# Four-layer graph network: a new order of operations on three engines in the third layer's edge pass

## The chip, the cores and the metric

The kernel runs on one core of a Trainium2 chip. The metric is the device time of one execution in microseconds (us), smaller is better; the time given for a kernel is the median of its runs. A core has five engines, each with its own instruction list that it works through in order: TensorE (PE in the profile, its weight loads PEld), VectorE (DVE), ScalarE (ACT), GpSimd (POOL) and SyncE (SP). They wait for each other through semaphores, counters that one instruction raises and another waits for.

## What is computed

12500 nodes with 64 features and 212500 edges, sorted by destination, go through four graph layers, each with a layer norm ahead of it and a residual add behind it. The change touches the third (`_L2_gnn_ref`, the layers being numbered from 0), and there the pass over the edges:

```python
def _L2_gnn_ref(nodes, edges, senders, receivers, Wq, bq, W0, b0, g0, beta0, W1, b1, g1, beta1, Wf, bf):
    ...
    x = jnp.concatenate([nodes[snd], nodes[rcv], edg], axis=-1)
    q = x @ Wq + bq
    h = _layer_norm(jax.nn.relu(x @ W0 + b0), g0, beta0)
    h = _layer_norm(jax.nn.relu(h @ W1 + b1), g1, beta1)
    logits = jax.nn.relu(h @ Wf + bf)
    m = jax.ops.segment_max(logits, rcv, num_segments=n)
    e = jnp.exp(logits - m[rcv])
    denom = jax.ops.segment_sum(e, rcv, num_segments=n)
    w = e / denom[rcv]
    out = jax.ops.segment_sum(q * w, rcv, num_segments=n)
    return jnp.reshape(jax.nn.leaky_relu(out), (out.shape[0], -1))
```

So each edge needs a small two-layer network on the sender's row, the receiver's row and the edge's 16 attributes, then a softmax over all edges of one receiver, then a weighted sum.

## The kernel before

The program is a row of stages, one block each: ranking of the edges, the softmax layer, the two passes of the second layer, the nodes' part of the third layer, its edge pass (`mlp_edges`), the fourth layer. The edge pass takes the sorted edges in 440 groups of G = 4 windows of 128 edges, each window belonging to one block of 128 nodes. All edges of a window lie on the 128 partitions.

Every engine works through the pass in turns, one for each group. A turn of an engine is a list of steps, and each step has a lag: in turn t the step with lag 3 works on group t - 3. The list handed to `mlp_pipelined` is thus the order of the work on that engine, written by hand, and nothing else reorders it. Ten turns (R2) form one pass of a hardware loop, between a few turns written out ahead of it and behind it. A step first waits for what it needs (`after(engine, semaphore, value)`); all steps behind it in the list wait along. SyncE loads the edge records (`win`), up to ten groups ahead; GpSimd gathers the senders' rows (`rows`), two windows ahead of and two behind its only other step, the first guess of an inverse square root (line 1087).

The steps of a turn t that matter here, with their lines:

- TensorE: `load_blocks` reads the numbers of four node blocks into registers (86); `sums` of group t-9 (1292) multiplies exponentials by rows; `peaks_of_edges` of t-8 (1282) carries each node's running maximum to its edges, by one-column products; `add_rows` of t-1 (1260, 1262) adds attribute and receiver terms; `mlp_turn1` of t-4 (1116) transposes; `turn_one_hots` of t (1253, 1254); `mlp_first` of t-2 (1040); `turn_logits` of t-7 (1275); `turn_rows` of t-1 (1020); `mlp_second` of t-4 (1135).
- ScalarE: `mlp_copy0` of t-2 (1030); `mlp_square1` of t-5 (1146, 1147), which waits for VectorE's logits; `mask_logits` of t-7 (1216); `mlp_copy1` of t-4 (1126), which waits for `mlp_turn1` and feeds `mlp_second`; `copy_one_hots` of t (1207, 1208); `mlp_square0` of t-2 (1050); `exp_logits` of t-8 (1225), four exponentials that wait for the negated peaks; `exp_peaks` of t-8 (1232).
- VectorE: `one_hots` of t (1320, `lo`, and 1325, four masks); `mlp_sums0` of t-3 and `mlp_sums1` of t-6 (1056, 1062, sums of squares); the variances of both (1080); `add_gathered` of t-1 (1335, 1336), which waits for `add_rows`; `minus_peaks_of_edges` of t-8 (1356), which waits for `peaks_of_edges`; `add_sums` of t-9 (1364, four accumulations); the Newton steps (1095 to 1097); `mlp_t` (1105) of t-3; `mlp_logit` (1154, 1156) of t-6; `peaks` of t-7 (1341 the maxima of transposed logits, 1346 the running maximum, 1349, 1351).

The waits of the peak products and of their reader are these:

```python
def peaks_of_edges(g):
    after(pe, s.now_done, g.c + 1, alone=True)
    after(pe, s.nme_done, g.c, alone=True)
...
def minus_peaks_of_edges(g):
    after(v, s.me_done, g.c + 1)
    after(v, s.ph_done, g.c - 1)
```

Of the kernel before, what the change touches and what calls it, by code (L numbers as in the profile page):

```python
# [74 lines left out]
def after(eng, sem, value, alone=False):  # L75


    if not (isinstance(value, int) and value <= 0):
        eng.wait_ge(sem, value)
        if alone:  # L80
            eng.nop(nofuse=True)
# [56 lines left out]
def mlp_pipelined(eng, z, stages):  # L138

    in_turns(eng, z.NG, z.NG, lambda at: 2 * z.NIT if at < R else 0, stages, R2)  # L140
# [861 lines left out]
def turned_p(k, norm):  # L1002
    return k.bank[4][:, norm * G // 2 * P:(norm + 1) * G // 2 * P]
# [21 lines left out]
def mlp_copy0(a, k, m):  # L1025

    s = k.s
    after(a, s.hT_p_done[0], m + 1)
    after(a, s.first_done, m)
    a.activation(k.hT[:, 0], turned_p(k, 0), ACT.Relu).then_inc(s.hT_done[0], 1)  # L1030
# [14 lines left out]
def mlp_square0(a, k, two, m):  # L1045
    s = k.s
    after(a, s.first_done, m + 1)
    after(a, s.ss_done[0], m)
    hc = k.bank[5 + two].rearrange("p (g d) -> p g d", g=G)[:, :, D:2 * D]
    a.activation(k.sq0[:], hc, ACT.Square).then_inc(s.sq_done[0], 1)  # L1050


def mlp_sums0(v, k, m):
    s = k.s
    after(v, s.sq_done[0], m + 1)
    v.tensor_reduce(k.ss[:, 0], k.sq0[:], AX, ALU.add).then_inc(s.ss_done[0], 1)


def mlp_sums1(v, k, two, m):
    s = k.s  # L1060
    after(v, s.sq_done[1], m + 1)
    v.tensor_reduce(k.ss[:, 1], k.sq1[:, two], AX, ALU.add).then_inc(s.ss_done[1], 1)
# [46 lines left out]
def mlp_turn1(pe, k, m, end):  # L1109

    s = k.s
    after(pe, s.t_done, m + 1, alone=True)
    after(pe, s.hT_done[1], m, alone=True)
    after(pe, s.hT_done[0], min(m + 3, end) if isinstance(m, int) else m + 3, alone=True)
    for q in range(G // 2):
        last = pe.transpose(turned_p(k, 1)[:, q * P:(q + 1) * P], k.t1[:, 2 * q:2 * q + 2, :].rearrange("p g d -> p (g d)"),
                            k.ident[:])
    last.then_inc(s.hT_p_done[1], 1)


def mlp_copy1(a, k, m):

    s = k.s
    after(a, s.hT_p_done[1], m + 1)
    after(a, s.second_done, m)
    a.activation(k.hT[:, 1], turned_p(k, 1), ACT.Relu, bias=k.w1b[:]).then_inc(s.hT_done[1], 1)
# [32 lines left out]
def mlp_edges(nc, z, k):  # L1159


    s, bank, first = k.s, k.bank, k.first
# [5 lines left out]
    dev = Deviations(k, first, first + 3)  # L1168
# [4 lines left out]
    with nc.Block() as block:  # L1173
# [26 lines left out]
        @block.scalar  # L1200
        def _(a):
            def copy_one_hots(g):

                after(a, s.negT_done, g.c + 1)
                after(a, s.me_done, g.c - R2 + 1)
                after(a, s.z_done, g.c)
                a.activation(k.atT[:], atT_p, ACT.Copy)
                a.activation(k.hotT[:, g.at], negT_p, ACT.Copy, scale=-1.0 / NEG, bias=1.0).then_inc(s.hotT_done, 1)

            def mask_logits(g):  # L1210

                after(a, s.logit_done, first + g.n + 1)
                after(a, s.ehT_done, g.c - 1)
                after(a, s.ph_done, g.c - 1)
                for i in range(G):
                    last = a.activation(k.eh[:, g.two, i, :], k.neg[:, g.at, i, :], ACT.Identity,
                                        bias=k.e[:, g.at, i:i + 1])
                last.then_inc(s.eh_done, 1)

            def exp_logits(g):  # L1220
                after(a, s.nme_done, g.c + 1)
                after(a, s.s_done, g.c - 1)
                after(a, s.eh_done, g.c + 1)
                for i in range(G):
                    last = a.activation(k.ph[:, g.two, i, :], k.eh[:, g.two, i, :], ACT.Exp,
                                        bias=k.nme[:, g.two, i:i + 1])
                last.then_inc(s.ph_done, 1)

            def exp_peaks(g):
                after(a, s.dd_done, g.c + 1)  # L1230
                after(a, s.sum_link, G * (g.c - 1))
                a.activation(k.cc[:, g.two], k.dd[:, g.two], ACT.Exp).then_inc(s.cc_done, 1)

            mlp_pipelined(a, z, [
                ((2,), lambda g: mlp_copy0(a, k, first + g.n)), ((5,), lambda g: mlp_square1(a, k, g.two, first + g.n)),
                ((7,), mask_logits),
                ((4,), lambda g: mlp_copy1(a, k, first + g.n)),
                ((0,), copy_one_hots), ((2,), lambda g: mlp_square0(a, k, g.two, first + g.n)), ((8,), exp_logits),
                ((8,), exp_peaks)])

        @block.tensor
        def _(pe):
            blocks = []

            def load_blocks(g):

                blocks[:] = table_values(nc, mybir.EngineType.PE, k.blks[DST], g.n * G + 1, G, z.NB - 1)

            def turn_one_hots(g):
                after(pe, s.neg_done, g.c + 1, alone=True)  # L1250
                after(pe, s.hotT_done, g.c, alone=True)
                for i in range(G):
                    pe.transpose(negT_p[:, i, :], k.neg[:, g.at, i, :], k.identb[:])
                pe.transpose(atT_p, k.win[:, g.at].rearrange("p g c -> p (g c)"), k.ident[:]).then_inc(s.negT_done, 1)

            def add_rows(g):

                after(pe, s.z_kept, g.n, alone=True)
                after(pe, s.hotT_done, g.c + 1, alone=True)
                pe.matmul(bank[0][:], k.atT[:], k.wqe4[:], start=True, stop=False, skip_group_check=True)  # L1260
                for i, b in enumerate(blocks):
                    last = pe.matmul(bank[0][:, i * 2 * D:(i + 1) * 2 * D], k.hotT[:, g.at, i, :],  # L1262
                                     k.tab[:, ds(b, 1), :].rearrange("p a d -> p (a d)"),
                                     start=False, stop=i == G - 1, skip_group_check=True)
                last.then_inc(s.z_done, 1)

            def turn_rows(g):
                after(pe, s.z_kept, g.n + 1, alone=True)
                mlp_turn0(pe, k, first + g.n)

            def turn_logits(g):
                after(pe, s.eh_done, g.c + 1, alone=True)
                after(pe, s.ms_done, g.c, alone=True)
                for i in range(G):
                    last = pe.transpose(mx_p[:, i, :], k.eh[:, g.two, i, :], k.ident[:])
                last.then_inc(s.ehT_done, 1)
# [4 lines that stand above are left out]
                for i in range(G):  # L1281
                    last = pe.matmul(me_p[:, i:i + 1], k.hotT[:, g.at, i, :], k.peak[:, ds(g.n * G + 1 + i, 1)],
                                     start=True, stop=True)
                last.then_inc(s.me_done, 1)

            def sums(g):

                after(pe, s.ph_done, g.c + 1, alone=True)
                after(pe, s.sum_link, g.c * G, alone=True)
                after(pe, s.nme_done, g.c + 1, alone=True)  # L1290
                for i in range(G):
                    last = pe.matmul(sum_p[:, i, :], k.ph[:, g.two, i, :], k.rows[:, g.at, i, D:2 * D + 1], start=True, stop=True)
                last.then_inc(s.s_done, 1)

            mlp_pipelined(pe, z, [
                ((1,), load_blocks), ((9,), sums), ((8,), peaks_of_edges), ((1,), add_rows),
                ((4,), lambda g: mlp_turn1(pe, k, first + g.n, first + z.NG)),
                ((0,), turn_one_hots), ((2,), lambda g: mlp_first(pe, k, g.two, first + g.n)), ((7,), turn_logits),
                ((1,), turn_rows), ((4,), lambda g: mlp_second(pe, k, first + g.n))])

        @block.vector
        def _(v):
# [55 lines left out]
            def add_sums(g):  # L1358
# [6 lines left out]
                                           ALU.mult, ALU.add).then_inc(s.sum_link, 1)  # L1365

            mlp_pipelined(v, z, [
                ((0,), one_hots), ((3,), lambda g: mlp_sums0(v, k, first + g.n)),
                ((6,), lambda g: mlp_sums1(v, k, g.two, first + g.n)), ((3, 6), lambda g0, g1: dev.variances(v, g0, g1)),
                ((1,), add_gathered), ((8,), minus_peaks_of_edges), ((9,), load_blocks), ((9,), add_sums),  # L1370
                ((3, 6), lambda g0, g1: dev.newton(v, g0, g1)), ((3,), lambda g: mlp_t(v, k, g.two, first + g.n)),
                ((6,), lambda g: mlp_logit(v, k, g.two, k.e[:, g.at], first + g.n)), ((7,), peaks)])
# [450 lines left out]
```

## Time and profile before

| | |
|---|---|
| median of 2 runs | 16026.17 us (16019.66 to 16032.69) |
| the profiled execution's own time | 16004.08 us |
| its span, first to last instruction | 16002.1 us |
| busy over the span: TensorE | 8515.2 us (53%) |
| VectorE | 9891.0 us (62%) |
| ScalarE | 4445.9 us (28%) |
| GpSimd | 9255.8 us (58%) |
| mean granted TensorE clock | 0.762 of full speed |

The stages differ much, as the page's slices of 400 us each show (busy tenths; PEclk is the granted clock of TensorE in tenths):

```profile
PE   1000000577777734444477788888888883333334
...
DVE  9999996577777743333356666666666665444441
ACT  1022221355555511111100344444444441000001
POOL 0177777666666647777700355555555553777771
PEclk9999999888888855555589888888888885555555
```

The edge pass of the third layer is the stretch of some ten slices in which TensorE is 8 tenths busy and VectorE 6. Shares of busy time say little on what bounds it; for that the timeline of a turn and the waits are read. In the timeline a row gives start, duration, engine, line, operation, what it writes and reads, and how many were merged; in brackets stand the idle time ahead of it and what ended it. "issue" means that nothing the profile shows was waited for. A matmul of four-byte numbers is recorded as two, so that a step of four windows shows as x8.

### The profile page before, as it was taken

To read this page: it belongs to the slowest core of one execution; us is meant where nothing else is said; L and a number is where in the kernel's file an instruction comes from. 1 tells how busy PE (TensorE), PEld (TensorE's weight loads), DVE (VectorE), ACT (ScalarE), POOL (GpSimd) and SP (SyncE) were. 2 spreads that over 40 slices of the span, in tenths; PEclk is the share of its full clock that TensorE was granted. 3 is DMA by queue.
4 is the path that set the end of the run, shared out by engine and by line. 5 is a ranking of instruction groups with operands and counts; after the bars stand their busy time and mean duration, and the time that the engine had idled before them with its cause. 6 is when DMAs were issued, how large, how long until landed. Compare 5 with 4: busy or idle time off the path is not lost. (4 is left out here: it accounts for less than half of the span.)

```text
span 16002.1 us, 296513 instructions
## 1 busy us (share of the span) xinstructions
PE 8515.2 (53%) x49436; PEld 7455.5 (47%) x49437; DVE 9891.0 (62%) x37607; ACT 4445.9 (28%) x17066; POOL 9255.8 (58%) x9200
## 2 busy tenths in 40 slices
PE   1000000577777734444477788888888883333334
PEld 1000000477777734444467566666666663333333
DVE  9999996577777743333356666666666665444441
ACT  1022221355555511111100344444444441000001
POOL 0177777666666647777700355555555553777771
PEclk9999999888888855555589888888888885555555
DMA  0000000111111311111133111111111112111112
GB/s 16 11 15 14 15 15 14 26 29 29 29 29 29 28 29 34 34 34 34 33 82 92 49 31 32 32 32 32 31 32 32 32 32 31 27 28 27 28 27 23
DMA packets 1531813, 492.02 MB, mean 31 GB/s; under 512 B 1300270, under 2 KB 1419878, under 8 KB 1531470
## 3 DMA queue, kind: packets, MB, share of 16 engines
q0 software_dynamic: 279040, 306.31, 9.3%
q1 hardware_dynamic: 1252430, 182.60, 7.6%
q14 instruction: 306, 2.51, 0.1%
q8 instruction: 37, 0.61, 0.0%
HBM read 393.00 MB, written 98.20 MB: 31 GB/s over the span
## 5 line engine op out<-in xcount | busy, mean ns | idle before, releaser
L548 POOL DMA_INDIRECT recd_dram<-rec,pos_st x1680 | 1701.2, 1013 | 1209.7 <-ACT pos_st L471 696.5
L595 POOL DMA_INDIRECT rows<-xl_dram,win x1760 | 1676.3, 952 | 989.3 <-DMA win<-recd_dram 513.1
L804 POOL DMA_INDIRECT recs_dram<-rows,place x1760 | 1729.6, 983 | 713.4 <-issue 511.7
L958 POOL DMA_INDIRECT rows<-h_dram,win x1760 | 1667.3, 947 | 729.2 <-issue 535.0
L1192 POOL DMA_INDIRECT rows<-a_dram,win x1760 | 1697.8, 965 | 492.1 <-issue 484.6
L651 PE MATMUL bank<-identb,shared 128*128 128x128 bf16 x1760 | 192.5, 240 | 3010.4 <-DVE shared L729 3007.6
L971 PE MATMUL bank<-rows,ph 128*128 128x64 f32 x3520 | 853.6, 424 | 1531.9 <-DMA rows<-h_dram,win 1531.9
L1087 POOL TENSOR_TENSOR guess<-var,half 128x8 f32<-128x8 f32 x471 | 782.7, 1662 | 1471.4 <-DVE var L1080 1471.3
L651 PEld LDWEIGHTS bank<-identb,shared 128*128 128x128 bf16 x1760 | 119.6, 105 | 3034.5 <-issue 3032.9
L971 PEld LDWEIGHTS bank<-rows,ph 128*128 128x128 f32 x3520 | 783.9, 328 | 1601.6 <-issue 1601.6
L987 DVE TENSOR_SCALAR ph<-iota,lo,win 128x128 f32<-128x128 f32 x1760 | 506.1, 350 | 885.0 <-PE bank L971 884.9
L380 DVE TENSOR_TENSOR_SCAN acc<-acc,shared 128x168 int32<-128x168 uint8 x1980 | 1012.0, 552 | 0.0
L852 DVE TENSOR_TENSOR lo<-win,b 128x4 f32<-128x4 f32 x440 | 72.3, 164 | 1499.6 <-DMA win<-recd_dram 1499.6
L629 ACT ACTIVATE ph<-eh,nme 128x128 f32<-128x128 f32 x1760 | 562.5, 390 | 1289.7 <-DVE nme L767 1289.7
L830 PE MATMUL bank<-identb,shared 128*128 128x128 bf16 x1760 | 257.6, 301 | 1224.7 <-DVE shared L856 1224.4
L843 PE MATMUL bank<-tab,shared 128*128 x3520 | 864.0, 427 | 46.5 <-DVE rows L865 41.6
L843 PEld LDWEIGHTS bank<-tab,shared 128*128 128x128 f32 x3520 | 783.8, 328 | 155.3 <-issue 155.1
L1262 PEld LDWEIGHTS bank<-tab,shared 128*128 128x128 f32 x3520 | 690.4, 275 | 300.4 <-issue 300.4
L465 ACT ACTIVATE rec<-attr_in 128x48 f32<-128x48 f32 x560 | 136.7, 244 | 2272.5 <-DMA recd_dram<-rec,pos_st 1756.1
L830 PEld LDWEIGHTS bank<-identb,shared 128*128 128x128 bf16 x1760 | 153.2, 127 | 1294.6 <-issue 1294.5
L1364 DVE SCALAR_TENSOR_TENSOR acc<-acc,cc,bank 128x65 f32 x1760 | 496.0, 282 | 388.9 <-issue 184.5
L898 PE MATMUL bank<-shared,ph 128*128 128x128 f32 x4160 | 618.2, 301 | 196.9 <-DVE acc L923 145.1
(257 smaller groups left out, 25397.5 us busy)
## 6 DMA issues: line engine op xcount, KB each, us to landing
win<-recd_dram SPq DMA_DIRECT2D x5280, 10.5 KB, 1.7
shared<-recs_dram SPq DMA_DIRECT2D x520, 134.0 KB, 2.1
rows<-xl_dram,win POOLq DMA_INDIRECT x1760
recs_dram<-rows,place POOLq DMA_INDIRECT x1760
rows<-a_dram,win POOLq DMA_INDIRECT x1760
win<-recs_dram SPq DMA_DIRECT2D x1760, 1.5 KB
rows<-h_dram,win POOLq DMA_INDIRECT x1760
recd_dram<-rec,pos_st POOLq DMA_INDIRECT x1680
```

Of the source, the lines that this page charges most:

```text
L380: v.tensor_tensor_scan(o.run, o.same[:, 0:cc], o.same[:, 0:cc], o.base[:, ds(b, 1)], ALU.add, ALU.bypass).then_inc(s.rank_link[key], 1)
L548: pool.indirect_dma_start(k.recd_dram, bass.IndirectOffsetOnAxis(ap=k.pos_st[:, half, c:c + 1].bitcast(U32), axis=0), k.rec[:, half, c, :] ...
L595: pool.indirect_dma_start(k.rows[:, g.at, i, columns], None, k.xl_dram, bass.IndirectOffsetOnAxis(ap=k.win[:, g.at, i, 0:1].bitcast(U32), ...
L629: last = a.activation(k.ph[:, g.two, i, :], k.eh[:, g.at % 4, i, :], ACT.Exp, bias=k.nme[:, g.two, i:i + 1])
L804: pool.indirect_dma_start(k.recs_dram, bass.IndirectOffsetOnAxis(ap=k.place[:, g.at, i:i + 1].bitcast(U32), axis=0), k.rows[:, g.at, i, 0: ...
L843: last = pe.matmul(z_p(g.two)[:, i, :], k.hotT[:, g.at, i, :], k.tab[:, ds(b, 1), 0:D].rearrange("p a d -> p (a d)"), start=True, stop=True)
L898: last = pe.matmul(k.bank[g.at][:, 0:P], k.ph[:, g.two, i, :], k.seg[:, g.at, i * RECS:i * RECS + P], start=i == 0, stop=i == SEG - 1)
L958: pool.indirect_dma_start(k.rows[:, g.at, i, 0:D], None, table, bass.IndirectOffsetOnAxis(ap=k.win[:, g.at, i, 0:1].bitcast(U32), axis=0)) ...
L971: last = pe.matmul(sum_p(g)[:, i, :], weighted[:, g.two, i, :], k.rows[:, g.at, i, 0:D], start=True, stop=True)
L1087: pool.tensor_tensor(k.guess[:], k.var[:], k.half[:], ALU.pow).then_inc(s.guess_done, 1)
L1192: pool.indirect_dma_start(k.rows[:, g.at, i, 0:2 * D], None, k.a2_dram, bass.IndirectOffsetOnAxis(ap=k.win[:, g.at, i, 0:1].bitcast(U32), ...
L1262: last = pe.matmul(bank[0][:, i * 2 * D:(i + 1) * 2 * D], k.hotT[:, g.at, i, :], k.tab[:, ds(b, 1), :].rearrange("p a d -> p (a d)"), star ...
```

## The change

Three lists of `mlp_edges` are written in another order. No step, wait, buffer or lag is changed.

```diff
             mlp_pipelined(a, z, [
                 ((2,), lambda g: mlp_copy0(a, k, first + g.n)), ((5,), lambda g: mlp_square1(a, k, g.two, first + g.n)),
-                ((7,), mask_logits),
+                ((7,), mask_logits), ((8,), exp_logits),
                 ((4,), lambda g: mlp_copy1(a, k, first + g.n)),
-                ((0,), copy_one_hots), ((2,), lambda g: mlp_square0(a, k, g.two, first + g.n)), ((8,), exp_logits),
+                ((0,), copy_one_hots), ((2,), lambda g: mlp_square0(a, k, g.two, first + g.n)),
                 ((8,), exp_peaks)])
...
             mlp_pipelined(pe, z, [
-                ((1,), load_blocks), ((9,), sums), ((8,), peaks_of_edges), ((1,), add_rows),
-                ((4,), lambda g: mlp_turn1(pe, k, first + g.n, first + z.NG)),
+                ((1,), load_blocks), ((9,), sums), ((1,), add_rows),
+                ((4,), lambda g: mlp_turn1(pe, k, first + g.n, first + z.NG)), ((8,), peaks_of_edges),
                 ((0,), turn_one_hots), ((2,), lambda g: mlp_first(pe, k, g.two, first + g.n)), ((7,), turn_logits),
                 ((1,), turn_rows), ((4,), lambda g: mlp_second(pe, k, first + g.n))])
...
             mlp_pipelined(v, z, [
-                ((0,), one_hots), ((3,), lambda g: mlp_sums0(v, k, first + g.n)),
-                ((6,), lambda g: mlp_sums1(v, k, g.two, first + g.n)), ((3, 6), lambda g0, g1: dev.variances(v, g0, g1)),
+                ((3,), lambda g: mlp_sums0(v, k, first + g.n)), ((6,), lambda g: mlp_sums1(v, k, g.two, first + g.n)),
+                ((0,), one_hots), ((3, 6), lambda g0, g1: dev.variances(v, g0, g1)),
```

The instruction lists show it turn by turn. On TensorE, in the loop's body, a turn stood so before, from the load of the block numbers on (a row is a line, an operation, what it writes and reads, its shape; `rows,ph` are the sums, `peak` the peak products, `wqe,atT` and `tab` the attribute and table products, `ident,t` the transposes of `mlp_turn1`):

```order
L86 TENSOR_LOAD steps
L1292 MATMUL bank<-rows,ph 128x65 x4
L1282 MATMUL bank<-peak,shared 128x1 x4
L1260 MATMUL bank<-wqe,atT 128x512
L1262 ISA
L1262 MATMUL bank<-tab,shared 128x128
```

Three more table products follow there, then L1116 and L1253. In the changed kernel the same turn's sums are followed by the attribute product:

```order
L86 TENSOR_LOAD steps
L1292 MATMUL bank<-rows,ph 128x65 x4
L1260 MATMUL bank<-wqe,atT 128x512
L1262 ISA
L1262 MATMUL bank<-tab,shared 128x128
```

and the peak products stand behind the table products and the transposes, ahead of the one-hots' transposes, and further down the last products of the turn:

```order
L1116 MATMUL bank<-ident,t 128x128 x2
L1282 MATMUL bank<-peak,shared 128x1 x4
L1253 MATMUL bank<-identb,shared 128x128 x4
L1254 MATMUL bank<-ident,win 84x128
L1040 MATMUL bank<-w1c,hT 128x256 x2
L1275 MATMUL bank<-ident,eh 128x128 x4
L1020 MATMUL bank<-ident,hs 128x128 x2
L1135 MATMUL bank<-w2c,hT 128x130 x2
```

The one-column peak products have moved past five matrix products and two transposes of one turn.

On ScalarE a turn, from the masks' addition of logits (`eh`) on, stood so before (`ph` are the exponentials, `hT<-bank,w1b` the biased copy, `atT` and `shared` the one-hot copies, `sq` a square, `cc` the peaks' exponential):

```order
L1216 ACTIVATE eh<-shared,e 128x128 x4
L1126 ACTIVATE hT<-bank,w1b 128x256
L1207 ACTIVATE atT<-bank 84x128
L1208 ACTIVATE shared<-bank 128x512
L1050 ACTIVATE sq<-bank 128x256
L1225 ACTIVATE ph<-eh,nme 128x128 x4
L1232 ACTIVATE cc<-dd 128x4
```

and stands so in the changed kernel:

```order
L1216 ACTIVATE eh<-shared,e 128x128 x4
L1225 ACTIVATE ph<-eh,nme 128x128 x4
L1126 ACTIVATE hT<-bank,w1b 128x256
L1207 ACTIVATE atT<-bank 84x128
L1208 ACTIVATE shared<-bank 128x512
L1050 ACTIVATE sq<-bank 128x256
L1232 ACTIVATE cc<-dd 128x4
```

The four exponentials have moved past four operations, to the place behind the masked logits.

On VectorE the piece of the difference between the running maximum's last step and the add of gathered rows (`ss<-sq` are the sums of squares, `lo` and `shared<-iotab,lo` the masks) is:

```order
 L1351 TENSOR_TENSOR dd<-dp,peak 128x4
+L1056 TENSOR_REDUCE ss<-sq 128x4
+L1062 TENSOR_REDUCE ss<-sq 128x4
 L1320 ISA
 L1320 TENSOR_TENSOR lo<-win,b 128x4
 L79 REGISTER_ALU
 L1325 TENSOR_SCALAR shared<-iotab,lo 128x128 x4
-L1056 TENSOR_REDUCE ss<-sq 128x4
-L1062 TENSOR_REDUCE ss<-sq 128x4
 L1080 TENSOR_SCALAR var<-ss 128x8
 L1335 TENSOR_TENSOR hs<-bank,rows 128x256
```

The two sums stand ahead of the masks; what follows the masks, the variances and the add, keeps its place.

## Rows read from the trace of the kernel before

**Rows 1.** Source view of line 1335: min/median/max ns, first to last start us
```profile
L1335 DVE TENSOR_TENSOR hs<-bank,rows x440: 423/425/426, 9048.9 to 13295.3; 128x256 f32<-128x256 f32 x147
```

**Rows 2.** Waits from 10000 to 13000 us: us in total, times, longest
```profile
POOL guess L1087 <- DVE var L1080: 961.1, 308, 7.2
DVE hs L1335 <- PE bank L1262: 556.9, 278, 3.7
...
PE bank L1282 <- DVE peak L1346: 240.0, 234, 1.6
...
DVE lo L1320 <- issue: 95.8, 30, 3.7
```

**Rows 3.** Timeline of TensorE: start, us, engine, line, operation, count, idle before
```profile
10035.14 1.08 PE L1292 MATMUL bank<-rows,ph 128*128 128x65 f32 x8 [0.90 <-ACT ph L1225]
10036.06 1.03 PE L1282 MATMUL bank<-peak,shared 128*128 x8
10036.94 1.10 PE L1260 MATMUL bank<-wqe,atT 84*128 84x512 f32 x2
10037.89 1.06 PE L1262 MATMUL bank<-tab,shared 128*128 x8
...
10039.00 0.39 PE L1253 MATMUL bank<-identb,shared 128*128 128x128 bf16 x4
...
10040.85 0.61 PE L1135 MATMUL bank<-w2c,hT 128*128 128x130 f32 x4
10042.39 1.08 PE L1292 MATMUL bank<-rows,ph 128*128 128x65 f32 x8 [0.93 <-ACT ph L1225]
10044.64 1.05 PE L1282 MATMUL bank<-peak,shared 128*128 x8 [1.17 <-DVE peak L1346]
```

**Rows 4.** Timeline of VectorE over the same turn
```profile
10039.04 0.42 DVE L1335 TENSOR_TENSOR hs<-bank,rows 128x256 f32<-128x256 f32 x1 [1.14 <-PE bank L1262]
...
10039.71 0.15 DVE L1356 TENSOR_SCALAR nme<-bank 128x4 f32<-128x4 f32 x1
...
10044.03 0.23 DVE L1346 TENSOR_TENSOR_SCAN peak<-fresh,peak,ms 128x4 f32 x1 [0.34 <-DVE ms L1341]
...
10046.33 0.17 DVE L1080 TENSOR_SCALAR var<-ss 128x8 f32<-128x8 f32 x1
```

**Rows 5.** Timeline, all engines, the turn where VectorE loops back
```profile
10067.09 0.42 DVE L1335 TENSOR_TENSOR hs<-bank,rows 128x256 f32<-128x256 f32 x1 [2.62 <-PE bank L1262]
...
10075.82 0.16 DVE L1320 TENSOR_TENSOR lo<-win,b 128x4 f32<-128x4 f32 x1 [3.19 <-issue]
...
10077.31 0.47 ACT L1126 ACTIVATE hT<-bank,w1b 128x256 f32<-128x256 f32 x1 [4.23 <-PE bank L1116]
...
10078.29 0.42 DVE L1335 TENSOR_TENSOR hs<-bank,rows 128x256 f32<-128x256 f32 x1
...
10078.96 0.15 DVE L1356 TENSOR_SCALAR nme<-bank 128x4 f32<-128x4 f32 x1
10079.15 1.28 ACT L1225 ACTIVATE ph<-eh,nme 128x128 f32<-128x128 f32 x4
...
10080.33 0.19 ACT L1232 ACTIVATE cc<-dd 128x4 f32<-128x4 f32 x1
```

**Rows 6.** Timeline of the turn behind that jump
```profile
10084.16 1.82 PE L1282 MATMUL bank<-peak,shared 128*128 x8 [1.57 <-DVE peak L1346]
...
10089.69 0.42 DVE L1335 TENSOR_TENSOR hs<-bank,rows 128x256 f32<-128x256 f32 x1 [3.67 <-PE bank L1262]
```

**Rows 7.** Windows: stretch, us, busy us by engine, PEclk, DMA share, GB/s
```profile
11000.00:12000.00 1000.00, 813.97 (x4823) 683.53 (x4822) 612.90 (x2570) 480.31 (x1646) 565.89 (x513) 0.85 0.15 32
...
10036.94:10044.63 7.69, 5.60 (x41) 4.65 (x40) 5.06 (x22) 4.44 (x16) 5.35 (x5) 1.00 0.18 40
```

**Rows 8.** Timeline of TensorE in the softmax stage: sums and the next group
```profile
5003.28 1.13 PE L644 MATMUL bank<-rows,ph 128*128 128x128 f32 x8
...
5004.69 0.63 PE L658 MATMUL bank<-ident,eh 128*128 128x128 f32 x4 [0.28 <-issue]
```

## The prediction, made before the changed kernel was run

> **What bounds the kernel now.** The change touches one of the program's stages, the edge pass of layer 3, so I first asked where it lies and how long its turn is. Its add of gathered rows on VectorE runs 440 times, from 9048.9 to 13295.3 us [rows 1]: 4246.4 / 439 = 9.67 us a turn, about 27% of the span. The grouped waits of the same stage show which engines wait for each other: VectorE waits for the table products on TensorE in 278 of 308 turns, and TensorE waits for VectorE's maxima ahead of the peak products in 234 of them, together 240.0 us, about 1 us each [rows 2]. That both wait, for each other, says that neither is full: a ring of dependences closes once a turn.
>
> The timeline of one turn shows the ring. I call the peak products P (line 1282), the attribute and table products A (1260, 1262), the first transposes T (1116), the sums S (1292), the last products W (1135), all on TensorE. P starts at 10036.06, A behind it at 10036.94, its end releases the add on VectorE at 10039.04: 2.98 us [rows 3, 4]. VectorE then goes through its list without a stop until the maxima (line 1346) end at 10044.03 + 0.23 = 10044.26: 5.22 us [rows 4]. P starts 0.38 later, at 10044.64 [rows 3]. 2.98 + 5.22 + 0.38 = 8.58 us is a turn at TensorE's full clock, bound by this ring. TensorE alone has less to do: from S at 10035.14 to S at 10042.39, a turn in which P did not wait, are 7.25 us [rows 3]. VectorE alone needs 10046.33 + 0.17 - 10039.04 = 7.46 us [rows 4].
>
> Two things lift 8.58 to 9.67. First, once in ten turns VectorE's loop jumps back and its first operation, lo, starts 3.19 us late (30 times in 308 turns, 95.8 us); that turn takes 10078.29 - 10067.09 = 11.20 us [rows 2, 5]. Nine turns of 8.58 and one of 11.20 make 8.84. Second, TensorE's clock: it is granted 0.85 on average in the stage and 1.00 from an A whose P had not waited to the next P [rows 7]; the first is a mixture of the levels 2.4 and 1.2 GHz. In the turn behind the loop's jump P to add takes 10089.69 - 10084.16 = 5.53 us instead of 2.98 [rows 6]. The rest, 9.67 - 8.84 = 0.83 us a turn, I put down to the lower level. It comes behind stretches in which TensorE stood between W and S and again between S and P.
>
> **The change, part by part.** No operation is added or taken away.
>
> *TensorE.* P moves from ahead of A to behind T. A no longer waits for the maxima. P stands 0.92 + 2.06 us later in TensorE's list (S to the next group, then A and T from 10036.94 to 10039.00 [rows 3]), by when the maxima have long ended: P's wait of 1 us goes. But P's result feeds the negated peaks (nme, line 1356), which follow the add on VectorE. Before, nme starts 0.67 behind the add [rows 4]. Now P has to be over: A's end at 10038.95, T 0.22, P 1.05, and 0.09 as from A's end to the add [rows 3, 4], so nme starts 0.69 later behind a given end of A, with the accumulations, Newton steps and maxima behind it.
>
> *ScalarE.* The exponentials (1225) move ahead of the biased copy (1126), thus wait for nme and hold that copy and everything behind it: the one-hot copies, the square, the peak's exponential. W on TensorE waits for the biased copy. So there is a new ring, nme, exponentials, copy, W, S, A, T, P, nme. At full clock, from starts to starts: nme to exponentials 0.19, exponentials to the next on ScalarE 1.18, copy 0.47 [rows 5]; release of TensorE 0.38 (as maxima to P [rows 3, 4]; the bounds are 0.04, the gap from nme to the exponentials [rows 5], and 0.46); W to S 1.45. That last term holds TensorE's load of the block numbers into registers, which stands between them: today it is 10042.39 - 10040.85 = 1.54, partly a wait for the exponentials, and in the softmax stage the sums and the next group, with the same load between them, start 1.41 apart [rows 3, 8]. I take 1.45, near the second, since S will no longer wait for the exponentials; bounds 1.2 and 1.54. Then S 0.92, A and T 2.06, P and release 1.05 + 0.09. Sum: 0.19 + 1.18 + 0.47 + 0.38 + 1.45 + 0.92 + 2.06 + 1.14 = 7.79 us; with both bounds 7.20 to 7.96. VectorE's own 7.46 lies just below, so its low end is 7.46. The new ring takes the lead by a little, and a turn at full clock is 8.58 - 7.79 = 0.79 us shorter. Behind the held copy, ScalarE ends its square some 3.2 us after nme (0.19 + 1.18, the copy and three more of about its length), while VectorE's sums of it come behind the maxima, over 4.5 us after nme [rows 4]: covered.
>
> *VectorE.* The two sums of squares move ahead of lo and the masks. All stand between the maxima and the add, so the add is ready at the same time: nothing, covered by the same 7.46. The masks end 0.7 later; their reader, the bf16 transposes on TensorE, starts behind A, T and now P, over 2 us later. Without that cover it would cost 0.7. Where the loop jumps back there is no cover: the transposes wait there and TensorE stands about 4 us, as VectorE does its 3.19. That turn takes VectorE's 7.46 + 3.19 = 10.65, with some wait for P 10.8, against 11.20.
>
> GpSimd waits for the variances 961.1 / 308 = 3.1 us in each turn [rows 2], so its own work is 6.6 us, and the variances keep their place: still hidden. SyncE's window loads run turns ahead.
>
> *The clock.* In the new list TensorE's idle stretches are shorter and apart: about 0.4 us ahead of W (7.79 - 7.25 with the gap behind W shortened a little), 0.84 between W and S (1.45 - 0.61), none between S and A. Today's stretches that precede the lower level hold the gap ahead of S and a further 1.17 ahead of P; where P did not wait, all from A to the next P ran at 1.00 [rows 3, 7]. So I expect the lower level mainly behind the loop's jump: there S, A, T and P at half speed cost about 3.0 us (the 5.53 - 2.98 = 2.55 for P and A, and some for S). Per ten turns: 9 x 7.79 + 10.8 + 3.0 = 83.9, or 8.39 a turn; with 0.06 for stray slow stretches 8.45. Gain 9.67 - 8.45 = 1.22 us, times 440 = 537 us. The profiled execution's span is 16002.1 and its time 16004.08; the median of the runs shown is 16026.17, 22 more. 16004 - 537 = 15467, and in terms of the median 15489, say **15490**.
>
> The Trainium skill (TensorE: Matmul & The Clock Gate, on a second failure mode, queue cycling) tells of a kernel in which TensorE's short idles between groups of matmuls made the clock go back and forth, the cost being paid between the bursts. By that rule the idles that stay would keep it falling, and the time would be that of rival B. The trace agrees so far as the stage's 0.85 goes, and disagrees in the turns in which P did not wait.
>
> **The rivals.** *A, the clock stays up everywhere*, behind the jump too: (9 x 7.79 + 10.8) / 10 = 8.09 a turn, gain 1.58 x 440 = 695, time 15330. Against it: the turn behind the jump is slow now [rows 6], and the stretch in which TensorE stands there stays. *B, the clock falls as often as now*: 8.09 + 0.83 = 8.92, or, as more of the new ring lies on TensorE (S and T join), 0.83 x 3.6 / 2.55 = 1.17 and 9.26; gains of 330 to 180 us, 15696 to 15846. For it: the gap between W and S stays. *C, other waits fill in*: ScalarE's held copy and VectorE's later nme each add a few tenths of slips beyond the sum, so that a turn at full clock stays near 8.3 and the mean near 9.4 with the clock as now: 120 us, 15906. For it: three rings of 7.25, 7.46 and 7.79 lie close together and hand jitter on. *D, slower*: the new ring has S, A, T, P in series with 3.67 us on other engines. At the lower level S costs 2 x 0.92 and the others 3.20 x 5.53 / 2.98 = 5.94, so that a turn is 3.67 + 1.84 + 5.94 = 11.4, or 3.6 more; were TensorE at that level throughout, the time would be 1.73 x 440 = 761 us longer, 16790. It decides from 9.67 = 8.09 + 3.6 x f, f = 0.44 of the turns, on. Against it: a slower TensorE also stands less.
>
> **How the numbers follow.** A measurement of this kernel tells 2%, some 320 us, from no change: faster means below 15705. Chances: the forecast (15390 to 15600) 0.42, A 0.15, B 0.22, C 0.13, D 0.08. Faster: 0.42 + 0.15 and two fifths of B, 0.66; same: the rest of B, C, and a little of D, 0.28; slower 0.06. The range leaves out half of A, half of C and D: 15320 to 15880.
>
> **What would show it.** In the profile after: TensorE's wait for the maxima ahead of P gone; VectorE waiting at nme for P, some 0.3 to 0.5 us in most turns; ScalarE's wait moved from the biased copy to the exponentials; TensorE waiting at W for the biased copy, about 0.4; turns of 7.5 to 8.0 between jumps; granted clock 0.93 or more in the stage. It is wrong if the add still waits 1.8 us for A in most turns, if the clock stays at 0.85, or if W waits for over a microsecond.

## The result, and the profile after

The changed kernel takes 15539.48 us (median of 2 runs, 15537.83 to 15541.13) against 16026.17: a ratio of 0.9702, 95% interval 0.9679 to 0.9726. The forecast was 15490. Its profiled execution took 15537.83 us with a span of 15535.9, 466 us less than before.

All of that lies in the edge pass. The source view of line 1335 (the add on VectorE) of the changed kernel, which answers to [rows 1]:

```profile
L1335 DVE TENSOR_TENSOR hs<-bank,rows x440: 409/419/426, 9043.6 to 12825.9; 128x256 f32<-128x256 f32 x147
```

From first to last add are 3782.3 us instead of 4246.4, 464 less; a turn takes 3782.3 / 439 = 8.62 us on average instead of 9.67. The page's slices of the changed kernel show the stretch shorter and its granted clock higher, at 8 and 9 tenths in turn where it was 8.

The grouped waits of the changed kernel from 10000 to 12600 us, 298 turns (who waited for whom, us in total, times, longest), answer to [rows 2]:

```profile
ACT ph L1225 <- DVE nme L1356: 974.7, 298, 6.8
...
PE bank L1292 <- issue: 272.3, 278, 1.6
...
DVE hs L1335 <- issue: 125.1, 86, 2.6
PE bank L1020 <- ACT hT L1126: 111.7, 271, 1.8
...
DVE nme L1356 <- PE bank L1282: 38.6, 106, 1.1
```

TensorE's wait ahead of the peak products for the maxima (240.0 us) is gone. VectorE's wait ahead of the add, for the table products, was 556.9 us in 278 of 308 turns and is left in 86 of 298, 125.1 us. The view puts it down to "issue", but in each of the 86 the add starts 0.09 us behind the end of the table products, and all are turns in which TensorE was slow (below). New are ScalarE's exponentials waiting for the negated peaks in every turn, TensorE's line 1020 waiting for the biased copy, 0.4 us each time, and "issue" ahead of the sums S, 0.98 us each time: TensorE's load of the block numbers. The source view of line 86 has that load in the turn shown next (ns, start in us; q is the engine's sequencer):

```profile
L86 PEldq TENSOR_LOAD <-steps x1: 997/997/997, 10076.2 to 10076.2; - x1
```

One turn of the ring in the changed kernel, the timeline that answers to [rows 3] (R is line 1020, the transposes ahead of the last products W; S the sums, A the attribute and table products, P the peak products; on VectorE line 1336 is the second half of the add and line 1356 the negated peaks; line 1126 is ScalarE's biased copy):

```profile
10073.83 0.16 DVE L1356 TENSOR_SCALAR nme<-bank 128x4 f32<-128x4 f32 x1
...
10075.21 0.45 ACT L1126 ACTIVATE hT<-bank,w1b 128x256 f32<-128x256 f32 x1
...
10075.80 0.41 PE L1020 MATMUL bank<-ident,hs 128*128 128x128 f32 x2 [0.35 <-ACT hT L1126]
...
10076.07 0.68 PE L1135 MATMUL bank<-w2c,hT 128*128 128x130 f32 x4
...
10077.67 1.08 PE L1292 MATMUL bank<-rows,ph 128*128 128x65 f32 x8 [0.92 <-issue]
...
10078.59 1.08 PE L1260 MATMUL bank<-wqe,atT 84*128 84x512 f32 x2
...
10080.61 0.95 PE L1282 MATMUL bank<-peak,shared 128*128 x8
...
10081.10 0.41 DVE L1336 TENSOR_TENSOR rows<-bank,rows 128x256 f32<-128x256 f32 x1
...
10081.60 0.16 DVE L1356 TENSOR_SCALAR nme<-bank 128x4 f32<-128x4 f32 x1
```

The negated peaks of this turn start at 10073.83 and those of the next at 10081.60: 7.77 us. Most turns are of this kind, at full clock. But not all. The windows view of the changed kernel (stretch, us, busy us of PE, PEld, DVE, ACT, POOL, granted clock, DMA share, GB/s), for a stretch of that turn, for an ordinary turn with a slow part, and for the turn behind VectorE's jump:

```profile
10074.85:10081.60 6.75, 5.47 (x43) 4.56 (x42) 5.60 (x25) 3.68 (x14) 4.39 (x6) 1.00 0.17 43
10089.35:10098.76 9.41, 8.12 (x51) 6.56 (x49) 5.90 (x27) 4.51 (x16) 7.01 (x7) 0.82 0.17 35
...
10039.14:10050.50 11.36, 8.92 (x42) 7.49 (x41) 5.92 (x27) 4.51 (x16) 8.65 (x8) 0.67 0.14 33
```

Of the 115 turns between 10000 and 11000 us, 72 take 7.7 to 8.1 us, 25 about 9.4, and 18 more than 10: the twelve of a jump, five of those behind one, and one other. In a turn of 9.4 TensorE stood ahead of R and ahead of S as in any other, and then had A at half speed. In the one above the attribute product took 1.79 us where it took 1.08:

```profile
10094.09 1.79 PE L1260 MATMUL bank<-wqe,atT 84*128 84x512 f32 x2
```

Of the 41 turns behind a jump in the whole stage 14 take over 9.8 us and 25 about 7.9.

### The profile page after: what moved, and what is told of

The parts are those of the page before. It is cut to its first block and busy times, and to the rows that moved or that the text cites. A ratio compares the mean times of both kernels' runs of the same rounds, so it can differ in the third digit from the quotient of the medians.

```text
span 15535.9 us, 296555 instructions
## 1 busy us (share of the span) xinstructions
PE 8252.9 (53%) x49436; PEld 7204.3 (46%) x49437; DVE 9825.3 (63%) x37607; ACT 4379.2 (28%) x17066; POOL 9264.3 (60%) x9200
## 5 line engine op out<-in xcount | busy, mean ns | idle before, releaser
L1225 ACT ACTIVATE ph<-eh,nme 128x128 f32<-128x128 f32 x1760 | 562.1, 390 | 1397.3 <-DVE nme L1356 1397.3
L629 ACT ACTIVATE ph<-eh,nme 128x128 f32<-128x128 f32 x1760 | 562.5, 390 | 1290.7 <-DVE nme L767 1279.6
L843 PEld LDWEIGHTS bank<-tab,shared 128*128 128x128 f32 x3520 | 783.6, 327 | 167.2 <-issue 166.8
L1262 PEld LDWEIGHTS bank<-tab,shared 128*128 128x128 f32 x3520 | 598.3, 240 | 288.9 <-issue 288.9
```

Of the source, the lines that this page charges most:

```text
L629: last = a.activation(k.ph[:, g.two, i, :], k.eh[:, g.at % 4, i, :], ACT.Exp, bias=k.nme[:, g.two, i:i + 1])
L843: last = pe.matmul(z_p(g.two)[:, i, :], k.hotT[:, g.at, i, :], k.tab[:, ds(b, 1), 0:D].rearrange("p a d -> p (a d)"), start=True, stop=True)
```

## The experiments

All times are medians of four runs or more, in us; the kernel before was run beside them on the same chip (16011 to 16013 us), and the ratios are to it. Differences to the changed kernel are to its 15539, beside which the kernel before took 14 us more than here: they are uncertain by about that. The names of the steps are those of the prediction.

**Each part by itself.** Four kernels undo one part of the change or keep one alone; the edits are those of the diff.

TensorE's part alone:

> The kernel before with TensorE's list alone in the new order (peak products behind the transposes). Theory 1, the gain is P's lost wait and the ring through ScalarE's held copy is a price of the ScalarE part: without that part the last products W never wait for the biased copy, the load of block numbers starts early, and the sums S start when the exponentials are over, about 0.5 us sooner (nme to S 3.3 instead of 3.83 us). The ring is then 7.2 us, below VectorE's own 7.46, so a turn at full clock takes 7.5 us and the time is 0.27 x 440 = 120 us below the changed kernel, 15420. Rival, the three parts are needed together: with the exponentials behind the copies and the square, S waits for them, a turn at full clock stays at 8.2 us or more and the time is 15750 or above.

Measured: 15263, ratio 0.9533 (0.9517 to 0.9549). One part of three brings more than all three. Theory 1 held in kind: W no longer waits for the copy, and most turns take 7.4 to 7.7 us, where it had 7.5. It gave 120 us less than the changed kernel's 15539, and 276 came. It had counted the ring alone, and the turns of 9.4 us go as well: in the whole stage, outside the jump's turns and those behind them, one turn of 357 is over 9 us, where the changed kernel has 99, and the granted clock from 10000 to 12000 us is 0.95.

ScalarE's part undone:

> The changed kernel with ScalarE's list as before (exponentials behind the square). Theory 1: as with TensorE's part alone, 15420, W's wait for the biased copy gone, turns of 7.5 us at full clock. Rival: 15750 or above, S waiting for the exponentials. If this and the run with TensorE's part alone agree within 40 us, VectorE's part is worth nothing.

```diff
-                ((7,), mask_logits), ((8,), exp_logits),
+                ((7,), mask_logits),
                 ((4,), lambda g: mlp_copy1(a, k, first + g.n)),
-                ((0,), copy_one_hots), ((2,), lambda g: mlp_square0(a, k, g.two, first + g.n)),
+                ((0,), copy_one_hots), ((2,), lambda g: mlp_square0(a, k, g.two, first + g.n)), ((8,), exp_logits),
```

Measured: 15159, ratio 0.9466 (0.9450 to 0.9481). The early exponentials thus cost 381 us of what the other two parts give. The timeline of this kernel, the negated peaks and then TensorE, shows why:

```profile
10056.95 0.15 DVE L1356 TENSOR_SCALAR nme<-bank 128x4 f32<-128x4 f32 x1
...
10058.26 0.38 PE L1020 MATMUL bank<-ident,hs 128*128 128x128 f32 x2
...
10058.48 0.61 PE L1135 MATMUL bank<-w2c,hT 128*128 128x130 f32 x4
...
10060.02 1.08 PE L1292 MATMUL bank<-rows,ph 128*128 128x65 f32 x8 [0.93 <-ACT ph L1225]
```

R does not wait. W comes 10058.48 - 10056.95 = 1.53 us behind the negated peaks instead of 10076.07 - 10073.83 = 2.24, and S 3.07 instead of 3.84, although S now waits for the exponentials. The windows view of this kernel gives the clock:

```profile
10000.00:12000.00 2000.00, 1681.08 (x12033) 1456.86 (x12031) 1469.39 (x6400) 1213.25 (x4096) 1413.80 (x1280) 0.97 0.18 40
```

0.97 against 0.89 in the changed kernel over the same stretch, and the turns of 9.4 us are gone: of the 357 turns of the stage away from the jumps one is over 9 us. So the 381 us have two parts: a ring longer by 0.3 to 0.7 us, and TensorE's slow stretches.

VectorE's part undone:

> The changed kernel with VectorE's list as before (masks ahead of the sums of squares). Theory 1, the masks' place is covered by more than 2 us except where the loop jumps back, where earlier masks release TensorE's transposes 0.7 us sooner: 15540, at most 30 us less (42 jumps x 0.7). Rival, the sums ahead of the masks matter (the variances wait for the sums' result when these come last, 0.1 us in a turn bound by VectorE): up to 440 x 0.1 = 44 us more, 15585.

Measured: 15690, ratio 0.9806 (0.9790 to 0.9823), 150 us above the changed kernel. Both theories fell short: the rival's direction, three times its size. Undoing it in the kernel without ScalarE's part (15263 against 15159) costs 105 us. VectorE's timelines of an ordinary turn, from the running maximum to the add, show it, first with the part undone:

```profile
10056.14 0.23 DVE L1346 TENSOR_TENSOR_SCAN peak<-fresh,peak,ms 128x4 f32 x1 [0.34 <-DVE ms L1341]
...
10056.74 0.16 DVE L1320 TENSOR_TENSOR lo<-win,b 128x4 f32<-128x4 f32 x1
10056.94 0.74 DVE L1325 TENSOR_SCALAR shared<-iotab,lo 128x128 bf16<-128x128 bf16 x4
10057.60 0.41 DVE L1056 TENSOR_REDUCE ss<-sq 128x4 f32<-128x256 f32 x1
10057.93 0.41 DVE L1062 TENSOR_REDUCE ss<-sq 128x4 f32<-128x256 f32 x1
10058.44 0.17 DVE L1080 TENSOR_SCALAR var<-ss 128x8 f32<-128x8 f32 x1
10058.58 0.42 DVE L1335 TENSOR_TENSOR hs<-bank,rows 128x256 f32<-128x256 f32 x1
```

and then in the changed kernel:

```profile
10078.66 0.23 DVE L1346 TENSOR_TENSOR_SCAN peak<-fresh,peak,ms 128x4 f32 x1 [0.34 <-DVE ms L1341]
...
10079.20 0.41 DVE L1056 TENSOR_REDUCE ss<-sq 128x4 f32<-128x256 f32 x1
10079.52 0.41 DVE L1062 TENSOR_REDUCE ss<-sq 128x4 f32<-128x256 f32 x1
10079.85 0.15 DVE L1320 TENSOR_TENSOR lo<-win,b 128x4 f32<-128x4 f32 x1
10080.04 0.74 DVE L1325 TENSOR_SCALAR shared<-iotab,lo 128x128 bf16<-128x128 bf16 x4
10080.70 0.16 DVE L1080 TENSOR_SCALAR var<-ss 128x8 f32<-128x8 f32 x1
10080.77 0.41 DVE L1335 TENSOR_TENSOR hs<-bank,rows 128x256 f32<-128x256 f32 x1
```

From maximum to add are 2.44 us in the one and 2.11 in the other, for the same operations. The variances need the second sum of squares. Right behind it they start 0.51 us after its start; with the masks between, the result is there, and the next operation (lo) starts 0.33 after it. That is 0.18 of the 0.33 us. The add behind the variances starts 0.14 after them instead of 0.07, and the first operation behind the maxima's steps comes 0.06 later; of these two I know no cause. 0.33 us in each of 440 turns would be 145 us, but not all of the 150 is this sum: outside the jump's turn and the one behind it, turns below 8.2 us grew from 7.73 to 7.90 us on average, and the rest of the loss lies in TensorE's slow turns. The granted clock from 10000 to 12000 us is 0.85 instead of 0.89. Why it is lower here no run shows.

TensorE's part undone:

> The changed kernel with TensorE's list as before (peak products ahead of the table products); ScalarE's and VectorE's parts stay. Theory 1, the whole gain is TensorE's part: the ring of 8.58 us is untouched, the held copy delays W by about 1 us but S plus 0.92 still ends before the maxima do, so 16030, between 15980 and 16080. Rival, the earlier exponentials alone bring a part of the gain since S was held by them in 257 of 308 turns: 15850 or less.

Measured: 16038, ratio 1.0012 (1.0002 to 1.0021). As theory 1 has it: the other two parts are worth nothing without TensorE's. The ring through P's wait for the maxima still sets the turn.

**What about the early exponentials costs?** They hold the biased copy, or they hold what is behind it.

> The changed kernel with the exponentials moved one place back, behind the biased copy and still ahead of the one-hot copies and the square. The copy is then not held by the negated peaks, and the exponentials are over 1.5 us after these. Theory 1, the price of the ScalarE part is the held copy and not the early exponentials: TensorE's products R and W do not wait, S starts 2.4 us after the negated peaks instead of 3.83, the ring is about 6.4 and VectorE bounds the turn at 7.1 to 7.4: 15120, below the kernel with ScalarE's list undone (15158) or equal to it. Rival, early exponentials cost by holding the one-hot copies or the square, which TensorE and VectorE need: 15250 or more.

```diff
-                ((7,), mask_logits), ((8,), exp_logits),
-                ((4,), lambda g: mlp_copy1(a, k, first + g.n)),
+                ((7,), mask_logits),
+                ((4,), lambda g: mlp_copy1(a, k, first + g.n)), ((8,), exp_logits),
```

Measured: 15076, ratio 0.9413 (0.9398 to 0.9429), 464 us below the changed kernel by a move of one place, and 83 below the kernel in which ScalarE's part is undone. It is the held copy. The timeline of this kernel:

```profile
10049.09 0.15 DVE L1356 TENSOR_SCALAR nme<-bank 128x4 f32<-128x4 f32 x1
10049.28 1.28 ACT L1225 ACTIVATE ph<-eh,nme 128x128 f32<-128x128 f32 x4 [1.02 <-DVE nme L1356]
...
10050.62 0.61 PE L1135 MATMUL bank<-w2c,hT 128*128 128x130 f32 x4
...
10051.66 1.08 PE L1292 MATMUL bank<-rows,ph 128*128 128x65 f32 x8 [0.42 <-DVE acc L1364]
```

The exponentials are still early, 0.19 behind the negated peaks, but W does not wait, and S starts 1.04 behind W. TensorE's load is under way while TensorE works. The source view of line 86 has its start ahead of R's at 10050.41, where in the changed kernel it is 10076.2, behind W's:

```profile
L86 PEldq TENSOR_LOAD <-steps x1: 999/999/999, 10050.2 to 10050.2; - x1
```

What S waits for last in this turn is VectorE's accumulation of the group before. S starts 2.57 us behind the negated peaks at 10049.09, where theory 1 gave 2.4. The granted clock from 10000 to 12000 us is 0.97, so the 464 us are made of two things, as in the kernel with ScalarE's part undone: a shorter ring and the end of the turns of 9.4 us.

**What the load of block numbers costs.**

> The changed kernel with the sums S moved from the head of TensorE's list to its end (lag 8 instead of 9), so that the load of block numbers stands between S and the attribute products A, and W and S follow each other at once. It measures the term of the ring that the load makes. In the changed kernel W to S is 1.61 us and S to A 0.92. Theory: W to S becomes about 0.25 to 0.5 and S to A about 1.45 (as in the softmax stage), the ring is 0.6 to 0.8 us shorter than 7.75, VectorE takes over as the bound at 7.3 to 7.5, and with the idle stretches shorter the slow turns of 9.4 us between jumps go too: 15290. Rival, the load costs the same in either place and the ring stays: 15540.

```diff
-                ((1,), load_blocks), ((9,), sums), ((1,), add_rows),
+                ((1,), load_blocks), ((1,), add_rows),
...
-                ((1,), turn_rows), ((4,), lambda g: mlp_second(pe, k, first + g.n))])
+                ((1,), turn_rows), ((4,), lambda g: mlp_second(pe, k, first + g.n)), ((8,), sums)])
```

Measured: 15234, ratio 0.9512 (0.9496 to 0.9528), 306 us less than the changed kernel with the held copy left as it is. The grouped waits of this kernel from 10000 to 12000 us:

```profile
PE bank L1260 <- issue: 89.5, 223, 1.0
```

The wait for the load is 0.40 us a turn, ahead of A, where it was 0.98 ahead of S. In ordinary turns W to S is 0.5 and S to A 1.35, 1.85 together where it was 1.60 + 0.92 = 2.52. Ordinary turns take 7.3 to 7.6: VectorE's. The theory held, with 56 us more gain than it gave.

**Is it the idle time ahead of S that brings the lower clock?**

> The changed kernel with four more products on TensorE behind W in every turn (identity by identity into the bank that A overwrites next, 0.88 us at full clock, read by nobody), which fill the gap of 0.92 us between W and S and lengthen nothing that the load of block numbers does not already hold. Theory, the turns of 9.4 us between jumps are TensorE at its lower clock level behind that gap: granted clock above 0.95, no such turns, and as 25 of 96 ordinary turns have 1.65 us too much, 352 x 0.43 = 150 us less: 15390. Rival, the lower level comes from something else than the gap, or the filler delays S: clock 0.89, 15540 or more.

```diff
+            def fill_gap(g):
+                for i in range(4):
+                    pe.matmul(bank[0][:, i * P:(i + 1) * P], k.ident[:], k.ident[:], start=True, stop=True)
...
-                ((1,), turn_rows), ((4,), lambda g: mlp_second(pe, k, first + g.n))])
+                ((1,), turn_rows), ((4,), lambda g: mlp_second(pe, k, first + g.n)), ((1,), fill_gap)])
```

Measured: 15377, ratio 0.9599 (0.9583 to 0.9615), 163 us less by added work. The timeline of this kernel shows the gap filled, the windows view the clock:

```profile
10046.96 0.68 PE L1135 MATMUL bank<-w2c,hT 128*128 128x130 f32 x4
10047.48 1.05 PE L1297 MATMUL bank<-ident 128*128 128x128 f32 x8
10048.62 1.08 PE L1292 MATMUL bank<-rows,ph 128*128 128x65 f32 x8
```

```profile
10000.00:12000.00 2000.00, 1811.25 (x13267) 1556.43 (x13268) 1406.99 (x6030) 1087.64 (x3857) 1332.44 (x1206) 0.98 0.18 37
```

W to S is 1.66 us, no shorter than in the changed kernel, and the ordinary turns take 7.8 as there. But 102 of the 121 turns between 10000 and 11000 us do, and none between jumps takes 9.4; the other 19 are the jump's turns and seven of those behind them. The clock from 10000 to 12000 us is 0.98 instead of 0.89. The ring is untouched, so the 163 us are the price of the lower level: over the stage some 150 of them come from the turns between jumps and some 20 from those behind a jump.

So the 9.4 us turns need the gap behind W. The other kernels show that it does not bring them by itself. With ScalarE's part undone TensorE still stands about 0.93 us ahead of S in nearly every turn, but hardly ever ahead of R, and one of the 357 turns is over 9 us. With the sums last it stands 0.5 us ahead of R and hardly ever ahead of S, and none is. Of the kernels with TensorE's part only the changed one, and the one with VectorE's part undone, have both stretches in a turn, and these two have the slow turns. The kernels differ in the length of their turns too: no run takes R's wait away and keeps that length.

**VectorE's load.**

> The kernel with ScalarE's list undone (15158 us) with one more edit: VectorE's load of its block numbers moved from behind the negated peaks to ahead of the add of gathered rows, where VectorE is still busy with the masks. There the accumulations start 0.74 or 0.33 us behind the negated peaks, held by that load. Theory, turns are bound by VectorE: 0.2 to 0.6 us less where VectorE is the bound, but TensorE's own ring through the exponentials is 7.0 to 7.1, so mean gain 0.3 x 395 = 120 us, 15040. Rival, the load is hidden by TensorE's ring and nothing comes, 15160.

```diff
-                ((1,), add_gathered), ((8,), minus_peaks_of_edges), ((9,), load_blocks), ((9,), add_sums),
+                ((9,), load_blocks), ((1,), add_gathered), ((8,), minus_peaks_of_edges), ((9,), add_sums),
```

Measured: 15111, ratio 0.9434 (0.9418 to 0.9449), 47 us less, where 120 was expected. The accumulations' wait for the load is gone. The grouped waits from 10000 to 12000 us of the kernel with ScalarE's part undone, and of this one:

```profile
DVE acc L1364 <- issue: 156.1, 256, 0.9
```

```profile
DVE acc L1364 <- issue: 24.8, 146, 0.2
```

0.6 us a turn became 0.1, but ordinary turns only went from 7.0 to 7.7 down to 7.0 to 7.3: as expected in kind. That TensorE's ring through the late exponentials is next, and took more of the gain than I had allowed it, is argued and not shown: in the median turn the negated peaks start 1.0 us behind P's start, about as P ends, but only in one turn of six does P hold them clearly.

> The changed kernel with both edits that helped: the exponentials one place back (15076 us) and VectorE's load of block numbers ahead of the add of gathered rows (worth 47 us in the kernel with ScalarE's list undone). Theory, VectorE bounds the turns now: the accumulations start 0.4 to 0.9 us behind the negated peaks because of the load, in half of the turns; without it VectorE's turn is 6.8 to 6.9 instead of 7.1 and the time 0.25 x 350 = 90 us less, 14990. Rival, TensorE's own 7.0 us a turn is reached and nothing comes, 15070.

Measured: 15004, ratio 0.9369 (0.9354 to 0.9385), with ordinary turns of 6.8 to 7.1 us. That is 536 us, 3.4%, below the changed kernel, and all of it is order: three lists as in the change, the exponentials one place further back, VectorE's load two places forward. The source view of line 1335 in this kernel:

```profile
L1335 DVE TENSOR_TENSOR hs<-bank,rows x440: 418/425/427, 9053.1 to 12301.8; 128x256 f32<-128x256 f32 x147
```

3248.7 / 439 = 7.40 us a turn. What is left above 6.9 is mostly the jumps' turns, of 11.3 to 11.7 us.

## Why the prediction held, and where it did not

The time came out 49 us above the forecast, inside the range, and the mean turn was 8.62 us instead of 8.45. Part of this is luck. The forecast added 22 us for the distance between the profiled execution and the median; for the changed kernel that distance was 2, and from profile to profile the miss is 15538 against 15467, 71 us. And the terms do not all stand.

*What bounds the kernel.* Right: the ring of A, the add, the maxima and P. With TensorE's list undone the time did not move (ratio 1.0012), with TensorE's part alone the turn fell from the ring's 8.58 to VectorE's own, 7.4 to 7.7.

*The new ring.* Forecast 7.79, measured 7.75 to 7.78, but by terms that cancel. The copy releases R, not W. I had read that W needs it and overlooked that the transposes ahead of W (`mlp_turn0`) wait for the same count of the same copy. R starts 0.14 us behind the copy's end (the copy ran from 10075.21 for 0.45 us, R from 10075.80), W 0.27 later; my release of 0.38 straight to W happened to give nearly the same W, 2.22 behind the negated peaks where it is 2.24. W to S, the load, was 1.45 in the sum and measured 1.60, outside my bound of 1.54. P and its release were 1.14 and measured 0.99. The bound of 1.54 was drawn from a turn in which the load had started at 10040.5, ahead of R and W. In the changed kernel, where R waits, it starts 0.1 us behind the start of W.

*VectorE's part worth nothing.* Wrong. I reasoned by order, "all stand between the maxima and the add", and left out that the time between the two depends on the order: 2.44 us or 2.11, of which 0.18 is an operation whose input is the result just ahead of it. The part is worth 150 us in the changed kernel, through a longer turn and a lower clock, and 105 in the one without ScalarE's part.

*The clock, only behind the jump.* Wrong as well. A quarter of the ordinary turns still lose 1.65 us, and the clock is 0.89, not the 0.93 that I gave as the mark. Rival B, the clock as often low as before, was half true: the stage's clock lies between 0.85 before and 0.93. I had foreseen the two idle stretches nearly at their sizes, 0.4 and 0.84 us, and they are 0.36 ahead of R and 0.92 behind W. What failed is the step from there: that such stretches, shorter than before and apart, leave the clock up. They do not, and taking away either of them did. Behind the jump it was the other way about: I had put the lower level there in every pass, and 25 of 41 turns behind a jump run at 7.9 us. The Trainium skill (TensorE: Matmul & The Clock Gate, section A second HAM failure mode: psum-queue depth-cycling) tells of short idle stretches of TensorE between groups of matmuls behind which the clock goes back and forth. This kernel agrees: the longer of its two stretches is 0.92 us, and filling it raised the granted clock from 0.89 to 0.98.

*The jump.* Forecast 10.8 for its turn, measured 11.5 to 12.0 in most passes. Its rows, VectorE's timeline of the changed kernel and then TensorE's:

```profile
10035.88 0.42 DVE L1056 TENSOR_REDUCE ss<-sq 128x4 f32<-128x256 f32 x1 [3.12 <-issue]
...
10038.17 0.17 DVE L1080 TENSOR_SCALAR var<-ss 128x8 f32<-128x8 f32 x1 [0.61 <-issue]
```

```profile
10031.76 1.08 PE L1292 MATMUL bank<-rows,ph 128*128 128x65 f32 x8 [1.50 <-issue]
```

I had counted one late instruction, 3.19 us. The variances are late by another 0.61; they were by 0.5 in the kernel before, so that this could have been read there. TensorE has a late instruction of its own once in ten turns, 0.57 us on top of the 0.93 ahead of S; before, where S waited for the exponentials, the same place showed 1.14 to 1.19, some 0.2 on top. The turn behind the jump takes 11.36 in this pass, 3.6 more than 7.75 instead of my 3.0, but most passes do not have this slow turn.

*The negated peaks waiting for P.* Expected in most turns, 0.3 to 0.5 us; the waits name it in 106 of 298, 38.6 us in all. It is there more often and smaller. Before, the negated peaks start 0.33 us behind the second half of the add (line 1336), as at 10039.38 and 10039.71. In the changed kernel it is more in three turns of four, in the median 0.48; in the turn shown it is 10081.60 - 10081.10 = 0.50, and P has just ended, at 10080.61 + 0.95 = 10081.56. So P does close the ring in most turns, and VectorE's own list, with its load, is only some 0.15 us shorter. (The 0.69 us that I gave for the delay of the negated peaks is 0.60 by the same rows: 10038.95 + 0.22 + 1.05 + 0.09 = 10040.31 against 10039.71. The sum of the ring does not use it.)

The sizes together, over the whole stage and from negated peaks to negated peaks: the jump's turn takes 11.77 us on average and the one behind it 9.11, together 20.9 instead of the forecast 21.6. Of the other 357 turns 258 take 7.73 on average and 99 take 9.45, together 8.20 a turn, where the forecast had 7.79 and 0.06 for stray slow stretches. Eight of these per ten turns are 2.7 us too much, the pair 0.7 too little. So the forecast time is close because the clock was down in other turns than I had said, at about the price that I had given it.

## What to carry to other kernels

Where engines walk hand-written lists, find the ring of waits that closes once a turn and sum it from starts to starts; then, for each instruction moved ahead, name every reader of what it now holds up. Here one step ahead of a copy cost 464 of 936 us (16012 - 15076), and the copy's reader was not the step that seemed to read it. A part of a change that looks neutral or helpful is best measured undone: this change was 3.0% with all three parts, 5.3% without one of them. A load of register values is best placed where work stands ahead of it in the engine's list, not behind a wait: here that was worth 306 us on TensorE and 47 on VectorE.

## What the runs showed of the hardware

- Added matrix products made the kernel faster: four more float32 matmuls in each turn (recorded as eight) in an idle gap, 163 us less, the granted clock 0.98 instead of 0.89.
- A load of register values occupies TensorE's sequencer for 1.0 us (996 to 1014 ns in 298 turns) and VectorE's for 0.59. If a wait stands directly ahead, it shows as an idle of 0.92 to 0.98 us; with eight recorded matmuls ahead of it, 0.40.
- On VectorE, an operation that needs the result of the one directly ahead starts about 0.2 us later than one that does not (0.51 against 0.33 us from start to start, behind a sum of squares of 0.41 us).
- Short idle stretches lowered TensorE's clock together and not singly: with 0.36 us ahead of one group of products and 0.92 ahead of another in each turn, a quarter of the turns between jumps had a slow part; with the first or the second gone, at most one turn in 357.
- At a loop's jump VectorE starts about 3 us late once in ten turns, before the change as after (3.19 and 3.12 us in the rows shown), and 0.5 to 0.6 a few instructions on; TensorE has 0.6 us of its own.
